# Last expert layer: results scattered to token order by a number in each row, loaded plainly, and ten shared rows ahead of the tiles

## The diff under test

Each row of `X` gets a 257th column, so `X` is a view of a wider buffer `XA`. Ahead of the scatters of each choice GpSimd copies into that column, for eight rows at a time, the number of the place in token order at which this choice's result belongs; a set for the next choice is written when the scatters of those eight rows have landed. The scatters carry 257 values for each token, `moe_in` is as wide, and SyncE loads tiles of 128 x 257. VectorE reads the column of each loaded tile, takes the larger of it and the number of a spare place (for padding rows, which are zero), and converts it to an index. SyncE loads a tile's buffer again only when this has been done too. GpSimd scatters each tile's results by these indices from one of four buffers into `moe_out`, which now is in token order behind its spare part; SyncE no longer stores results. After the last of these scatters SyncE loads each row's four results by one plain DMA of 512 KB, into ten buffers that lie where the experts' first weights were. Ten shared rows instead of eight stand ahead of the tiles, and the combines of row pairs begin with the first of the six rows behind them. The loop over tiles is unrolled by four instead of two. Semaphores and the buffers of zeros are made to fit.

```diff
@@ -1822,9 +1822,11 @@
 FH = FI // 2
 SE = 704 // FI
 TILES = (NB * P * RK + RE * (P - 1)) // P
-
-
-def sparse_moe_stage(nc, g, w_sh, w_ex, zeroed, xbuf, ybuf, out):
+XW = D + 1
+SPARE = TILES * P
+
+
+def sparse_moe_stage(nc, g, w_sh, w_ex, marks_dram, zeroed, xbuf, ybuf, out):
 
 
 
@@ -1832,10 +1834,10 @@
 
     HID = SE * FI
     NCH, LASTK = -(-HID // P), HID % P
-    FIRST = 8
+    FIRST = 10
     QROWS, NPAIR = 2, NB // 2
-    DEPTH = 4
-    X, ident = g["X"], g["ident"]
+    DEPTH, NYB = 10, 4
+    X, XA, ident = g["X"], g["XA"], g["ident"]
     with ExitStack() as ctx:
         sb = lambda n, s, dt=F32: ctx.enter_context(nc.sbuf_tensor(f"m_{n}", s, dt))
         bank = [ctx.enter_context(nc.psum_tensor(f"m_bank{i}", [P, 512], F32)) for i in range(8)]
@@ -1849,9 +1851,13 @@
         order = Sorted(sb, RE, RK, TILES)
         expert, slot_u = order.expert, order.slot_u
         sls, hs, hTs = [sb(f"sls{u}", [P, FI]) for u in range(2)], [sb(f"hs{u}", [P, HID]) for u in range(2)], sb("hTs", [P, NCH, P])
-        xs, xTt, sl, h, hT, ysb = ([sb(f"{n}{u}", shape) for u in range(2)] for n, shape in (
-            ("xs", [P, D]), ("xTt", [P, KC, P]), ("sl", [P, FI]), ("h", [P, FI]), ("hT", [FH, 2, P]), ("ysb", [P, D])))
-        got = [sb(f"got{i}", [P, RK, D]) for i in range(DEPTH)]
+        xs, xTt, sl, h, hT = ([sb(f"{n}{u}", shape) for u in range(2)] for n, shape in (
+            ("xs", [P, XW]), ("xTt", [P, KC, P]), ("sl", [P, FI]), ("h", [P, FI]), ("hT", [FH, 2, P])))
+        ysb, place_u = [sb(f"ysb{i}", [P, D]) for i in range(NYB)], sb("place_u", [P, TILES], U32)
+        marks = sb("marks", [P, RK * NB + TILES])
+        place, spare = marks[:, 0:RK * NB].rearrange("p (k b) -> p k b", k=RK), marks[:, RK * NB:]
+        room = Room(weg.rearrange("p c e f -> p (c e f)"))
+        got = [room.take([P, RK, D]) for i in range(DEPTH)]
         stats, mv, ve, rstd = sb("stats", [P, 2, 6]), sb("mv", [P, NB, 2]), sb("ve", [P, NB]), sb("rstd", [P, NB])
 
         ps_q = [bank[u].rearrange("p (r c s) -> p r c s", r=QROWS, c=KC) for u in range(2)]
@@ -1868,8 +1874,9 @@
             sem("mask_ready"), sem("rank_done"), sem("slots_ready"), sem("map_ready"), sem("dve_route"))
         up_done, ssilu, hs_ready, sT_done, sT_in, sy_done, acc_ready = (
             sem("up_done"), sem("ssilu"), sem("hs_ready"), sem("sT_done"), sem("sT_in"), sem("sy_done"), sem("acc_ready"))
-        scattered = sem("scattered")
-        xs_in, y_stored = [sem(f"xs_in{u}") for u in range(2)], [sem(f"y_stored{u}") for u in range(2)]
+        scattered = [sem(f"scattered{half}") for half in range(2)]
+        marks_in, marked, place_ready = sem("marks_in"), sem("marked"), sem("place_ready")
+        xs_in, y_stored = [sem(f"xs_in{u}") for u in range(2)], [sem(f"y_stored{i}") for i in range(NYB)]
         xT_done, xT_in, h_done, silu_ready, h_ready = sem("xT_done"), sem("xT_in"), sem("h_done"), sem("silu_ready"), sem("h_ready")
         hT_done, hT_in, y_done, y_read = sem("hT_done"), sem("hT_in"), sem("y_done"), sem("y_read")
         got_in = [sem(f"got_in{i}") for i in range(DEPTH)]
@@ -1881,37 +1888,49 @@
 
 
             def peeled(k):
-                period(k // 2, k % 2, lambda i: 0 <= k + i < TILES)
-
-            lo, hi = 4, (TILES - 4) // 2
-            for k in range(-lead, lo):
+                period(k // 4, k % 4, lambda i: 0 <= k + i < TILES)
+
+            hi = (TILES - 4) // 4
+            for k in range(-lead, 4):
                 peeled(k)
-            with eng.Fori(lo // 2, hi) as j:
-                for u in range(2):
-                    period(j, u, lambda i: True)
-            for k in range(2 * hi, TILES + lag):
+            with eng.Fori(1, hi) as j:
+                for v in range(4):
+                    period(j, v, lambda i: True)
+            for k in range(4 * hi, TILES + lag):
                 peeled(k)
 
         with nc.Block() as block:
             @block.sync
             def _(sp):
+                sp.dma_start(marks[:], marks_dram).then_inc(marks_in, 16)
                 w_ex.fetch(sp)
-                sp.wait_ge(scattered, 16 * RK * NB)
-
-                def load(j, u, has):
-                    k = 2 * j + u
-                    if has(0):
-                        if not isinstance(k, int) or k >= 2:
-                            sp.wait_ge(xT_done, k - 1)
-                        sp.dma_start(xs[u][:], xbuf[bass.ds(k * P, P), :]).then_inc(xs_in[u], 16)
-                    if has(-4):
-                        sp.wait_ge(y_read, k - 3)
-                        sp.dma_start(ybuf[bass.ds((k - 4) * P, P), :], ysb[u][:]).then_inc(y_stored[u], 16)
-
-                tile_periods(sp, load, 0, 4)
-                for b in range(NB):
+                for half in range(2):
+                    sp.wait_ge(scattered[half], 16 * RK * NB // 2)
+
+                def load(j, v, has):
+                    k, u = 4 * j + v, v % 2
+                    if not isinstance(k, int) or k >= 2:
+                        sp.wait_ge(xT_done, k - 1)
+                        sp.wait_ge(place_ready, k - 1)
+                    sp.dma_start(xs[u][:], xbuf[bass.ds(k * P, P), :]).then_inc(xs_in[u], 16)
+
+                def values(b):
+                    sp.dma_start(got[b % DEPTH][:], ybuf[SPARE + b * P * RK:SPARE + (b + 1) * P * RK, :].rearrange(
+                        "(p k) d -> p k d", k=RK)).then_inc(got_in[b % DEPTH], 16)
+
+                def store(b):
                     sp.wait_ge(x_out, b + 1)
                     sp.dma_start(out[b], X[:, b, :]).then_inc(stored, 16)
+
+                tile_periods(sp, load, 0, 0)
+                for i in range(NYB):
+                    sp.wait_ge(y_stored[i], 16 * ((TILES + NYB - 1 - i) // NYB))
+                for b in range(NB):
+                    if b >= DEPTH:
+                        sp.wait_ge(sums[b % 2], RK * ((b - DEPTH) // 2 + 1))
+                    values(b)
+                for b in range(NB):
+                    store(b)
                 sp.wait_ge(stored, 16 * NB)
 
             @block.tensor
...
@@ -2141,18 +2160,22 @@
                     nc.vector.scalar_tensor_tensor(acc[:, r, :], ps_y[0], sig[:, r:r + 1], X[:, r, :], ALU.mult,
                                                    ALU.add).then_inc(acc_ready, 1)
 
-                def tile_period(j, u, has):
-                    k = 2 * j + u
+                def tile_period(j, v, has):
+                    k, u = 4 * j + v, v % 2
                     if has(0):
                         dve.wait_ge(silu_ready, k + 1)
                         if has(-2):
                             dve.wait_ge(hT_done, k - 1)
                         nc.vector.tensor_tensor(h[u][:], ps_h[u][:, FI:2 * FI], sl[u][:], ALU.mult).then_inc(h_ready, 1)
+                    if has(1):
+                        dve.wait_ge(xs_in[1 - u], 16 * (2 * j + (v + 1) // 2 + 1))
+                        nc.vector.tensor_tensor(place_u[:, bass.ds(k + 1, 1)], xs[1 - u][:, D:XW], spare[:, bass.ds(k + 1, 1)],
+                                                ALU.max).then_inc(place_ready, 1)
                     if has(-1):
                         dve.wait_ge(y_done, k)
-                        if has(-3):
-                            dve.wait_ge(y_stored[1 - u], 16 * (j + (u - 1) // 2))
-                        nc.vector.tensor_copy(ysb[1 - u][:], ps_y[1 - u]).then_inc(y_read, 1)
+                        if has(-5):
+                            dve.wait_ge(y_stored[(v - 1) % NYB], 16 * (j + (v - 1) // NYB))
+                        nc.vector.tensor_copy(ysb[(v - 1) % NYB][:], ps_y[1 - u]).then_inc(y_read, 1)
 
                 cb = Chain(dve, dback, 2 * NB)
                 cb.start(0)
@@ -2162,7 +2185,7 @@
                     dve.wait_ge(acc_ready, 2 * i + 2)
                     for u in range(2):
                         b = 2 * i + u
-                        dve.wait_ge(got_in[b % DEPTH], 16 * RK * (b // DEPTH + 1))
+                        dve.wait_ge(got_in[b % DEPTH], 16 * (b // DEPTH + 1))
                     for k in range(RK):
                         for u in range(2):
                             b = 2 * i + u
@@ -2187,18 +2210,19 @@
                     if r:
                         accumulate(r - 1)
                 accumulate(FIRST - 1)
-                tile_periods(dve, tile_period, 0, 1)
+                tile_periods(dve, tile_period, 1, 1)
                 for r in range(FIRST, NB):
                     for e in range(SE):
                         shared_hidden(r, e)
                     if r > FIRST:
                         accumulate(r - 1)
-                        combine(r - FIRST - 1)
-                        if r > FIRST + 1:
-                            normalise(r - FIRST - 2)
+                    combine(r - FIRST)
+                    if r > FIRST:
+                        normalise(r - FIRST - 1)
                 accumulate(NB - 1)
-                combine(NPAIR - 1)
-                normalise(NPAIR - 2)
```

(51 more changed lines are left out.)

## The computation

```python
def _L1_ffn_ref(hidden_states, gate_w, expert_gate_up, expert_down, shared_gate_up, shared_down, shared_gate_vec):
    B, S, H = (4, 128, 256)
    E, K, I, SI = (16, 4, 176, 704)
    ...
    x = hidden_states.reshape(-1, H)
    routing_probs = jax.nn.softmax((x @ gate_w.T).astype(jnp.float32), axis=-1)
    topk_w, topk_idx = jax.lax.top_k(routing_probs, K)
    topk_w = topk_w / topk_w.sum(axis=-1, keepdims=True)
    combine = (jax.nn.one_hot(topk_idx, E, dtype=x.dtype) * topk_w[..., None]).sum(1)
    shared = _silu_mul(x @ shared_gate_up.T, SI) @ shared_down.T
    shared = shared * jax.nn.sigmoid(x @ shared_gate_vec.T)

    def step(acc, ew):
        w_gu, w_d, cw = ew
        h = _silu_mul(x @ w_gu.T, I)
        return (acc + h @ w_d.T * cw[:, None], None)
    sparse, _ = jax.lax.scan(step, jnp.zeros_like(x), (expert_gate_up, expert_down, combine.T))
    return (shared + sparse).reshape(orig_shape)
...
x = _layernorm(x + _L1_ffn_ref(x, ...), axis=-1)
```

## The kernel as it stood

| what | value |
| --- | --- |
| time, median of 3 runs (lowest to highest) | 2072.57 us (2071.29 to 2075.77) |
| the profiled execution | 2069.81 us, span 2068.0 us |
| first shared rows, the accumulations (L2141) of two of them in a row | at 1679.16 and 1687.54 us |
| combines (L2171) of the first two row pairs | at 1967.02 and 1978.20 us |
| TensorE busy and granted clock, 1800 to 1850 us | 50.00 of 50.00 us, 1.00 |
| TensorE busy and granted clock, 1980 to 2000 us | 11.52 of 20.00 us, 0.83 |
| TensorE busy and granted clock, 2000 to 2020 us | 14.94 of 20.00 us, 0.83 |

### One profiled run, no edit

How to read it: one execution, slowest core, us unless ns; L and a number is a source line. 1 busy time by engine, 2 the same in 40 slices (tenths; PEclk the granted TensorE clock), 3 DMA queues, 4 the chain that set the end, 5 groups by cost and what they waited for, 6 DMA issues and landing times. The chain is left out here.

```text
span 2068.0 us, 29847 instructions
## 1 busy us (share of the span) xinstructions
PE 1658.9 (80%) x8274; PEld 1095.3 (53%) x8294; DVE 1223.0 (59%) x2787; ACT 892.3 (43%) x2810; POOL 689.4 (33%) x662
## 2 busy tenths in 40 slices
PE   4877778665455478878999999999998777999965
PEld 3555533342232256645666666666665654777743
DVE  2888679769796645545666656666565231323255
ACT  3666600142251177745455554555445211333311
POOL 0333266214225501134344343443433065000174
PEclk9999989666686699989999999999999788999987
DMA  3111800010122100210000000000010432333332
GB/s 102 42 38 51 322 18 0 0 37 30 46 87 72 46 13 13 87 38 6 9 8 5 5 5 8 8 5 5 5 49 0 154 97 96 104 104 104 93 104 85
DMA packets 68347, 108.56 MB, mean 52 GB/s; under 512 B 9819, under 2 KB 55515, under 8 KB 67547
## 3 DMA queue, kind: packets, MB, share of 16 engines
q1 hardware_dynamic: 58563, 83.26, 12.0%
q0 software_dynamic: 8704, 23.08, 3.6%
q10 hardware_dynamic: 1008, 1.31, 0.2%
HBM read 60.04 MB, written 41.29 MB: 49 GB/s over the span
## 5 line engine op out<-in xcount | busy, mean ns | idle before, releaser
L1609 ACT ACTIVATE x_prob<-x_s,x_nb,x_rs 128x256 f32<-128x256 f32 x256 | 142.7, 563 | 183.3 <-DVE x_nb L1718 182.9
L507 ACT ACTIVATE a_prob<-a_ps_s,a_nmax 128x128 f32<-128x128 f32 x512 | 181.4, 401 | 17.5 <-DVE a_nmax L598 17.5
L2218 POOL DMA_INDIRECT m_got<-moe_out,m_slot_u x64 | 61.8, 966 | 236.9 <-DMA moe_out<-m_ysb 210.7
L1776 POOL TENSOR_TENSOR xT<-x_own,x_other 128x512 f32<-128x512 f32 x64 | 81.1, 1267 | 161.2 <-DVE x_other L1661 136.1
L1519 PE MATMUL x_s<-x_kT,x_qT 128*128 128x256 f32 x512 | 134.3, 386 | 0.0
L1537 PE MATMUL x_o<-x_pT,x_v 128*128 128x512 f32 x256 | 123.5, 605 | 6.3 <-ACT x_pT L1617 6.3
L1468 PE MATMUL x_F<-w_x_wq,x_xT 128*128 128x512 f32 x256 | 121.9, 599 | 7.1 <-ACT x_kT L1600 7.1
L507 ACT ACTIVATION_READ_ACCUMULATOR a_prob<-a_ps_s,a_nmax 128x1 f32 x512 | 122.9, 240 | 0.0
L1943 PE MATMUL m_bank<-mxq,xT 128*128 128x352 f32 x256 | 97.3, 511 | 31.4 <-DVE m_hs L2136 30.9
L1545 PE MATMUL x_p<-w_x_wo,xT 128*128 128x256 f32 x512 | 113.2, 379 | 0.0
L2150 DVE TENSOR_TENSOR m_h<-m_bank,m_sl 128x176 f32<-128x176 f32 x79 | 27.0, 341 | 142.6 <-ACT m_sl L2096 142.6
(11 more groups left out here) (321 smaller groups left out, 4094.4 us busy)
## 6 DMA issues: line engine op xcount, KB each, us to landing
moe_in<-zero SPq DMA_DIRECT2D x20, 512.0 KB, 14.4
m_xs<-moe_in SPq DMA_DIRECT2D x79, 128.0 KB, 2.1
moe_out<-m_ysb SPq DMA_DIRECT2D x79, 128.0 KB, 1.7
a_wv<-in_L_ffn_mxw SPq DMA_DIRECT2D x12, 512.0 KB, 3.7
w_ex_gu<-in_L_ffn_expert_gu SPq DMA_DIRECT2D x1, 5632.0 KB
mx_out<-mx_ysb SPq DMA_DIRECT2D x10, 512.0 KB, 3.2
a_xs<-X SPq DMA_DIRECT2D x32, 128.0 KB, 3.1
w_ex_down<-in_L_ffn_expert_down SPq DMA_DIRECT2D x1, 2816.0 KB
```

The costliest lines, as they stand in the source:

```text
L507: m = nc.scalar.activation(prob[:, h, :], ps_s[:, bank, at, :], ACT.Exp, bias=nmax[:, bank, at:at + 1], accum_out=sums[u][:, h:h + 1])
L1609: m = nc.scalar.activation(prob[i % 2][:, e, :], ps_s[i % 2][:, e, :], ACT.Exp, bias=nb[:, h:h + 1], scale=rs[u][:, h:h + 1], accum_out=su ...
L1776: nc.gpsimd.tensor_tensor(qr[:, j], own[j % 2][:], other[j % 2][:], ALU.add).then_inc(S["q_ready"], 1)
```

## Expected

The path was taken as the scatter chain, the tiles, then a tail with VectorE and TensorE taking turns. 2072.6 + 5.5 + 4 - 18.5 was given as 2063.5 us, range 2051 to 2076.

## On the chip

The kernel needs nearly the same time, 0.32% less.

The change takes 2065.25 us (median of 20 executions, 2060.49 to 2076.95); the kernel before takes 2074.85 us beside it (median of 20, 2069.80 to 2078.73). The ratio is 0.9968, with a 95% interval of 0.9957 to 0.9979: faster by 0.32%, about 6.6 us (4.4 to 8.9 by the interval). The two medians lie further apart, by 9.6 us, and the two means 6.9 us: eleven of the change's times lie between 2060.5 and 2065.6 us and nine between 2069.2 and 2077.0, so its median falls into the lower group. What follows goes by the ratio and says so where the medians tell another size.

What follows compares the result with a forecast made beforehand.

Steps and rivals of the forecast that it cites:

- 18.5 won in the tail: Last result to kernel end: 114.7 us falls to 92 to 101, saving 14 to 22; the sum takes 18.5.
- 5.5 lost before the tiles: Scatter chain: eight number copies with waits, perhaps 0.7 us each, start the tiles about 5.5 us later.
- 4 lost in them: Tile loop: index conversion gates each buffer's next load, 4.9 to 5.2 us against 5.1; 4 us charged over 79 tiles.
- everything ahead of the last stage: Code before the last stage: the prediction gave no term for any shift there.
- 8 us to the first combine: Start of the tail: the first combine can start some 8 us into it.
- five turns of 12.1 to 13.7 us: Tail: after the first combine can start, five VectorE and TensorE turns follow, 12.1 to 13.7 us each.
- the last step: End of the tail: from the last combine to the end, 12 us as in the kernel before.
- ten rows fit into the time of the scatters: Before the tiles: ten shared rows at 8.4 us each fit into the time until the tiles start.
- the rows end at about 1753 us: Before the tiles: ten shared rows at 8.4 us each end at about 1753 us.
- the case for a slower kernel: Tile loop: conversion-gated loads stretch periods from 2.55 to 2.85 us, 24 us over 79 tiles, about 2083 us; chance 0.15.
- A term put at nothing: Tile loop: the prediction gave no term for unrolling the loop by four.

## Looking back

### Why the prediction held, and which of its terms were off

The prediction was 2063.5 us, a gain of 9.1 us: 18.5 won in the tail, 5.5 lost before the tiles and 4 lost in them (with 2072.6 for the kernel before, these terms add up to 2063.6). Measured were 2065.25 us and a gain of 0.32%, about 6.6 us by the ratio and 9.6 by the medians. That the number came out so near is partly luck. In the two profiles the tail won 14.6 us, 3.9 less than said; the start of the tiles lost 3.2, 2.3 less; the tiles lost 0.5, 3.5 less; and everything ahead of the last stage, which had no term, came 3.0 us later. These four misses cancel to about 1 us. Which way the kernel would go, and that the tail would bring it, was right.

- **Main cause: the tail, from the last tile's result leaving PSUM to the end, falls from 114.7 to 100.1 us, and only both parts of the change together do that: the plain loads in place of the gathers, and two more shared rows ahead of the tiles.** Ten rows ahead with the gathers kept shorten the tail to 110.8 us, and the kernel not at all (ratio 1.0001), as the tiles start 3.6 us later: the first normalisation still comes 32.8 us into the tail, behind 24 gathers, and the last combine of a row pair waits for GpSimd, which is busy with the last gathers. Plain loads with eight rows ahead leave the tail at 115.6 to 115.8 us, because TensorE's shared rows and VectorE's combines take turns of about 13.5 us there, and a pair's values that come earlier don't make a turn shorter. With both, the first combine starts 8.2 us into the tail instead of 13.7, five turns follow, and the two last combines run without shared rows between them. Each of the two rows takes a turn of 13.45 us out of the tail and leaves a combine of 5.5 to 6.0 us: 15.4 us for both, against measured falls of 15.7 us (two buffers for the loaded tiles) and 14.9 us (four). The rows were always moved together with the place of the combines, one row earlier; neither was tried alone, but the rows by themselves account for the fall.

- **The tail's terms.** Said were 8 us to the first combine, five turns of 12.1 to 13.7 us, two combines at about 6 us and 12 us from the last combine to the end: 92 to 101 in all. Measured were 8.2, five turns of 66.65 us in all (12.85 and four of about 13.45), 5.98 and 5.51, and 13.8: 100.1. The sum took 18.5 us off, a tail of 96.2. Of the 3.9 us that it missed, some 2 lie in the turns, which came in the longer half of their range, and 1.8 in the last step, which was taken over unchanged from the trace before. It is 13.8 to 13.9 us in all four kernels with plain loads and 11.9 us in the three with gathers, so it goes with the new scheme. The trace shows where. From the last combine's start to VectorE's last instruction both kernels take 6.4 us. What grew is SyncE's wait at the very end, from 2.5 to 4.4 us, for GpSimd's closing drain, the last instruction of its program in this stage: in the trace's records it takes 7.88 us in all four kernels with plain loads and 6.00 us in the three with gathers. So GpSimd sets the end of the tail, and not the stores of the output. Why the drain is longer no run shows.

- **The start of the tiles.** Charged were 5.5 us, from eight copies of the place numbers into the wider rows at 0.7 us each; no row gave that price. The tiles start 3.2 us later after the indices (86.9 to 90.1). The scatter chain is only 1.8 us longer (82.1 to 83.9 us after the indices): a copy between two scatters costs 0.19 us, and of the first copy's 1.36 us the first scatter gives back 0.95. With plain loads and eight rows ahead the tiles start 2.1 us later than before, so 1.1 of the 3.2 us come from the two rows. That ten rows fit into the time of the scatters was the step that missed: the tenth row's accumulation, begun at 1753.37 us, released the first tile's transposes, behind the tile's load. The forecast that the rows end at about 1753 us met the number by luck, as the indices came 3.0 us later than in the trace that it was read from.

- **The load behind the index conversion.** VectorE's conversion of a tile's place numbers into indices now has to be done before the tile's buffer is loaded again. Charged were 4 us over 79 tiles, and the case for a slower kernel rested on this wait. The mechanism was right: with four buffers for the loaded tiles instead of two, and nothing else changed, the ratio went from 0.9968 to 0.9930, about 7.9 us (3.9 by the medians), and with eight rows ahead from 1.0052 to 0.9985, about 13.9 us (11.7 by the medians). The size of 4 us is within the uncertainty of the first figure and too small for the second, a kernel that was not forecast. In the profile after, a load ends TensorE's wait 48 times; with four buffers and the same ten rows ahead, never. The trace after shows how small the margin is: one tile's transposes start at 1934.88 us and its conversion ends at 1937.51, 2.6 us later; with 2.1 us for landing that is 4.7 us and the issue, out of two periods of about 5.1 us. The profiles show only about 2.5 to 2.8 us of the cost. Both profiled executions with two buffers were among the shortest of their kernels; how the waits lie in longer ones no trace here shows.

  The Trainium skill, "DMA: Bandwidth & Descriptors", section "Anatomy of one DMA — SWDGE (gpsimd) path", puts a DMA's fixed cost at about 2.0 us for GpSimd's path and says that most of it is the receipt of the last bytes written. The trace agrees in size: GpSimd's scatters of results, 128 KB each, land 2.4 us after issue at the median, the data's own time included. SyncE's loads of 128.5 KB, issued another way, land in 1.9 us at least and 2.1 us at the median. What these times are spent on the trace does not show.

- **A term put at nothing: the loop unrolled by four.** With no load waiting, the tiles take 202.0 us, 2.0 less than before. A period of 2.61 us in place of 2.49 comes with each turn of the loop, and there are half as many. So the tile stage of the change, 0.5 us longer than before, is a loss of 2.5 and a gain of 2.0. The unrolling was not tried alone.

- **Ahead of the last stage nothing was charged.** In the profile after, the indices are ready at 1665.4 us instead of 1662.4. With the gathers kept and ten rows ahead, where all code ahead of the last stage is that of before, it is 1665.1, so a shift of this size comes without any cause in the code; with rows 257 wide in the kernel before it is 1663.4, and that kernel is no slower (ratio 0.9989, 0.9974 to 1.0004). So the profiles give no ground to charge the row width with it. The four kernels that zero a buffer of 257-wide rows have their second stage start at 277.7 to 279.0 us, the three others at 272.6 to 276.1; whether the zeroing costs these few microseconds wasn't tried alone.

### What to carry to other kernels

When one engine's transfers and the work of two others overlap at the end of a kernel, taking the transfers away shortens only what waited for them: first find what sets the turns without them, and move work of that out of the tail in the same step. A buffer that gets a second reader is free only when the later of the two is done; where the reload then has less slack than a DMA needs to land, as here with about 2.1 us, give the buffer another copy. Don't price a wait with no margin by one profile: here the profiles showed 2.5 us, where many runs showed about 7.9 us by the ratios and 3.9 by the medians. And look at what the end of a kernel really waits for: here it was GpSimd's drain, and the stores of the output had landed over 4 us earlier.

### What the runs showed of the hardware

A small GpSimd copy of 128x8 values between two indirect DMAs took 0.21 us and set the next DMA back by 0.19 us, while the first one of the stage took 1.36 us. GpSimd's first indirect DMA of the stage took 1.09 us behind that copy and 2.04 us where it came first itself. GpSimd's closing drain took 7.88 us in the four kernels that scatter results and 6.00 us in the three that gather them, and everything waited for it. Each turn of the loop over tiles made one period 2.61 us long instead of 2.49. Rows of `X` at an odd stride of 257 values cost nothing that could be measured over the whole kernel (ratio 0.9989, 0.9974 to 1.0004). And 64 gathers of 128 KB, started 1.25 us apart, could be replaced by 16 plain loads of 512 KB, the first two of which, those of one row pair, had landed at 1968.06 us, 4.9 us after the last scatter of results (1963.15).
